# Layout of Q and K and the place of two router dot products in a cross-attention and mixture-of-experts kernel

## The chip, the cores and the metric

The kernel runs on one core of a Trainium2 chip. The metric is the device time of one execution in microseconds; 4018.38 us is the median of three runs of the kernel before (4016.29 to 4018.84).

## What is computed

64 sequences of 128 tokens with 512 features go through one layer: cross-attention to 128 context rows of 256 features (16 heads of 128), then a mixture of 8 experts of which each token takes two. All of it is float32.

```python
# attention, x + attn(layernorm(x), ctx)
q = rmsnorm((xn @ Wq).reshape(B, 128, 16, 128), gq)     # norm over the 128 of a head
k = rmsnorm((ctx @ Wk).reshape(B, 128, 16, 128), gk)
v = (ctx @ Wv).reshape(B, 128, 16, 128)
attn = softmax(einsum('bqhd,bkhd->bhqk', q, k) / sqrt(128))
x = x + einsum('bhqk,bkhd->bqhd', attn, v).reshape(B, 128, 2048) @ Wo
# experts, x + moe(layernorm(x))
logits = xn @ router_w.T                                 # 8 per token
w = softmax(top2(logits))
x = x + sum over the two experts e of  w_e * (silu(gate_e) * up_e) @ w2_e
```

## The kernel before

**Stages.** The program has three: two attention passes of eight heads each, and the expert stage. The second attention pass also normalizes the result and routes (`route` is true there): it computes the eight logits of every token and writes the lists of tokens by expert. The expert stage walks over 135 tiles of 128 rows taken from those lists.

**Units.** An attention pass runs over units of one sequence and four heads, so two units a sequence (even: `j == 0`, odd: `j == 1`) and 128 units a pass. Each engine has its own queue, written by hand in the function `unit(u, it, n)` of that engine, and the steps of one unit are spread over several calls: at call `u` TensorE makes K, V and Q of unit `u`, the scores of unit `u - 2`, and attention times V and the output product of unit `u - 3`. The order on TensorE is K, attention times V, scores, V, (the transposes of x in the first pass, two small count products in the second), Q, output product, transposes of p. Semaphores name what each step waits for. All products of activations and weights are made from three float32r matmuls of high and low parts (lines 661 to 663).

**Q and K on their way to the scores.** ScalarE sums the squares of K and Q by head (`squares`, line 783), VectorE makes 1/rms from it in five small steps (`norm_step`, lines 865 to 874). The scale of Q goes into the exponential (`sscale`). K's scale and both gain vectors go into K: GpSimd multiplies `rs` of K by `gq * gk` (line 1101), VectorE multiplies `ps_k` by it (line 1041). Both are turned by VectorE in blocks of 32x32 (`turn`, line 988), sent to memory by SyncE (`send`) and fetched back with the blocks exchanged (`fetch`, line 561: four DMAs), which gives `qT` and `kT` with the head's 128 features on the partitions. `qT` has the order (block, row, head), `kT` the order (block, head, row). TensorE loads `qT[:, m.s, :, :, h]` as the stationary operand of the scores and streams `kT` (line 712).

**Softmax.** VectorE takes the maximum (line 1010) and makes the bias; ScalarE makes four exponentials with their sums (line 828); VectorE inverts the sums, GpSimd scales p (line 1109), TensorE transposes p (line 754), ScalarE copies pT (line 849).

**Router.** The logits are eight dot products over 512 features, each one VectorE instruction with an accumulated output (line 908), dealt out over five places of two units (`LOGITS`, `logits_of`). `choose` then ranks them; `count` and `enter` place the tokens.

**GpSimd** also splits the context into high and low parts (`split_c`) and the expert weights (`ew_h`, `ew_l`), and issues the indirect stores to the lists.

Of the kernel before, what the change touches and what calls it, by code (L numbers as in the profile page):

```python
# [28 lines left out]
P = 128  # L29
# [64 lines left out]
def build(nc, x, ctxT, Wq, Wk, Wv, Wo, gq, gk, router_w, w1T, w2T, out):  # L94
# [31 lines left out]
    with ExitStack() as keep:  # L126
# [46 lines left out]
        with ExitStack() as att:  # L173
# [51 lines left out]
            q_blocks, qT = sb("q_blocks", [P, 2, 4, 32, 4]), sb("qT", [P, 2, 4, 32, 4])  # L225
            k_blocks, kT = sb("k_blocks", [P, 2, 4, 4, 32]), sb("kT", [P, 2, 4, 4, 32])
# [4 lines left out]
            g_rows = sb("g_rows", [P, 3, P])  # L231
            logits = sb("logits", [P, E])
            best = sb("best", [P, E])
# [16 lines left out]
            with nc.Block() as block:  # L250
                with ExitStack() as ctx:
# [29 lines left out]
                    @block.vector  # L281
                    def _(dve):
                        nc.vector.memset(eps[:, :], RMS_EPS)
                        nc.vector.memset(ss[:, :], 1.0)
                        nc.vector.memset(one[:, :, :], 1.0)
                        nc.vector.memset(ones_b[:, :], 1.0)

                        nc.vector.memset(pad[:, :, 0:1], 2 * T)
                        nc.vector.memset(pad[:, :, 1:2], 0)
                        dve.wait_ge(g_in, 32)  # L290
                        nc.vector.tensor_tensor(g_rows[:, 2, :], g_rows[:, 0, :], g_rows[:, 1, :], ALU.mult
                                                ).then_inc(setup_done, 1)

                    @block.sync
                    def _(sp):
                        for i, g in enumerate((gq, gk)):
                            sp.dma_start(g_rows[:, i, :], g.rearrange("(o d) -> o d", o=1).broadcast_to([P, D])
                                         ).then_inc(g_in, 16)
# [85 lines left out]
            def attention_pass(ctx, pass_, route):  # L384
# [64 lines left out]
                if first_pass:  # L449
# [9 lines left out]
                k_turned, q_turned, k_factor = sems("k_turned q_turned k_factor")  # L459
# [3 lines left out]
                norm_step, max_done, bias_done, k_scaled, rden_done, o_lo = sems(  # L463
                    "norm_step max_done bias_done k_scaled rden_done o_lo")
# [5 lines left out]
                if route:  # L470


                    ln2_step, route_step, logits_done, gap_done, mask_done, gap_exp, counts_mm = sems(
                        "ln2_step route_step logits_done gap_done mask_done gap_exp counts_mm")
                    xn2_stored, entered = sems("xn2st0 xn2st1"), sems("ent0 ent1")
# [8 lines left out]
                LOGITS = (range(0, 1), range(1, 2), range(2, 5), range(5, 6), range(6, 8))  # L484
# [27 lines left out]
                def _(sp):  # L512
# [81 lines left out]
                    def unit(u, it, n):  # L594
# [30 lines left out]
                        if there(u, 1):  # L625
                            fetch(Quad(it, n - 1), q_moved, q_sent, qT, q_here)
# [28 lines left out]
                def _(pe):  # L655
# [31 lines left out]
                    def unit(u, it, n):  # L687
# [17 lines left out]
                        if there(u, 2):  # L705

                            m = Quad(it, n - 2)
                            wait(pe, q_here[m.s], (m.before + 1) * 64)
                            wait(pe, k_here[m.s], (m.before + 1) * 64)
                            wait(pe, exp_done, u - 2)  # L710
                            for h in range(4):
                                mm = pe.matmul(ps_s[:, h * P:(h + 1) * P].rearrange("p (i r) -> p i r", i=4),  # L712
                                               qT[:, m.s, :, :, h].rearrange("p i r -> p (i r)"),
                                               kT[:, m.s, :, h, :], start=True, stop=True)
                            mm.then_inc(s_mm, 1)
# [47 lines left out]
                def _(act):  # L763
# [35 lines left out]
                    def unit(u, it, n):  # L799
                        j, ahead = n % 2, seq(it, n // 2 + 1)  # L800
                        if there(u):
                            wait(act, k_mm, u + 1)
                            wait(act, norm_step, u * NORM)
                            squares(ps_k, 0, k_sq)
# [16 lines left out]
                        if there(u, 2):  # L821

                            wait(act, bias_done, u - 1)
# [32 lines left out]
                def _(dve):  # L856
# [47 lines left out]
                    def logits_of(q, part):  # L904
                        if part == 4:
                            dve.wait_ge(logits_done, q.b * len(LOGITS) + part)
# [9 lines left out]
                    def choose(q):  # L916
# [3 lines left out]
                        dve.wait_ge(logits_done, (q.b + 1) * len(LOGITS))  # L920
                        this = logits[:, :].rearrange("p (e o) -> p e o", o=1).broadcast_to([P, E, E])
# [68 lines left out]
                    def unit(u, it, n):  # L990
                        j, ahead = n % 2, seq(it, n // 2 + 1)
                        if there(u, 1):

                            wait(dve, q_sq, u)
                            m = Quad(it, n - 1)
                            turn(ps_q[:, :], m, q_blocks[:, m.s, :, :, :].rearrange("p j r h -> p h j r"), q_sent
                                 ).then_inc(q_turned, 1)
# [10 lines left out]
                        if there(u, 2):  # L1008
                            wait(dve, s_mm, u - 1)
                            nc.vector.tensor_reduce(smax[:, :], heads4(ps_s[:, :]), AX, ALU.max).then_inc(max_done, 1)  # L1010
                            wait(dve, max_done, u - 1)
                            nc.vector.scalar_tensor_tensor(out=sbias[:, :], in0=smax[:, :], scalar=-1.0,  # L1012
                                                           in1=sscale[:, n % 2, :], op0=ALU.mult, op1=ALU.mult
                                                           ).then_inc(bias_done, 1)
# [24 lines left out]
                        if there(u):  # L1039
                            wait(dve, k_factor, u + 1)  # L1040
                            nc.vector.tensor_tensor(k_sb[:, :], ps_k[:, :], k_sb[:, :], ALU.mult
                                                    ).then_inc(k_scaled, 1)
# [36 lines left out]
                def _(pool):  # L1079
# [13 lines left out]
                    def unit(u, it, n):  # L1093
                        j, ahead, routed = n % 2, seq(it, n // 2 + 1), seq(it, n // 2 - 4)
                        if j == 0 and there(u) and ahead.there:
                            split_c(ahead)
                        if there(u):

                            pool.wait_ge(norm_step, (u + 1) * NORM)
                            wait(pool, k_turned, u)  # L1100
                            nc.gpsimd.tensor_tensor(  # L1101
                                heads4(k_sb[:, :]), over_heads(rs[:, 0:4]),
                                g_rows[:, 2:3, :].broadcast_to([P, 4, P]), ALU.mult).then_inc(k_factor, 1)
# [292 lines left out]
```

## Time and profile before

| what | value |
|---|---|
| median of the runs | 4018.38 us |
| profiled execution | 4022.37 us |
| its span in the profile | 4020.5 us |
| TensorE busy | 3908.8 us (97%) |
| TensorE weight loads | 3421.5 us (85%) |
| VectorE busy | 2580.8 us (64%) |
| ScalarE busy | 1857.2 us (46%) |
| GpSimd busy | 1358.5 us (34%) |
| granted clock of TensorE, mean | 0.987 |

The profile is one execution, so what is worked out from it is set against its own span first and against the median after that. The first attention pass ends near 1540 us, the second near 3065 us, and the expert stage takes the rest. Busy time is the union of an engine's instructions; weight loads overlap matmuls.

### The profile page before, as it was taken

The numbers are of one execution on the slowest core, as the hardware profiler recorded it, in microseconds if no ns is written. First come the engines' busy times: TensorE is split into PE (matmuls) and PEld (weight loads), VectorE is DVE, ScalarE is ACT, GpSimd is POOL, SyncE is SP. The second block draws the span as 40 slices with busy tenths as digits, with TensorE's granted clock in tenths as the row PEclk, the third lists the DMA queues.
The fourth block names the chain that finished last, engine by engine and source line by source line (L and its number), as shares of the span: only waits on it lengthen the run. The fifth ranks groups of instructions, "written<-read, shape, count | busy, mean of one in ns | idle before, by whom it ended". The sixth has DMA issues, their size and how long they took to land. (4 is left out here: it accounts for less than half of the span.)

```text
span 4020.5 us, 82101 instructions
## 1 busy us (share of the span) xinstructions
PE 3908.8 (97%) x20132; PEld 3421.5 (85%) x20133; DVE 2580.8 (64%) x7321; ACT 1857.2 (46%) x8156; POOL 1358.5 (34%) x1310
## 2 busy tenths in 40 slices
PE   7999999999999996999999999999996999999999
PEld 5888888888888885888888888888885999999998
DVE  5555555555555554899999999999996333333333
ACT  5555555555555554555555555555552222222222
POOL 2232232322223321333333333333332333333333
PEclk9999999999999998999999999999997999999999
DMA  6555555555555555555555555555554655555543
GB/s 202 174 171 184 173 169 177 173 173 180 180 173 169 179 163 184 157 164 162 167 167 164 171 162 160 169 162 170 167 161 142 137 120 117 116 103 112 98 74 55
DMA packets 600209, 623.27 MB, mean 155 GB/s; under 512 B 88143, under 2 KB 395599, under 8 KB 600016
## 3 DMA queue, kind: packets, MB, share of 16 engines
q1 hardware_dynamic: 546368, 555.08, 44.1%
q0 software_dynamic: 34336, 67.28, 9.3%
q10 hardware_dynamic: 19440, 0.15, 0.2%
q8 instruction: 29, 0.48, 0.1%
q14 instruction: 36, 0.29, 0.0%
HBM read 337.12 MB, written 288.76 MB: 156 GB/s over the span
## 5 line engine op out<-in xcount | busy, mean ns | idle before, releaser
L1101 POOL TENSOR_TENSOR k_sb<-rs,g_rows 128x512 f32<-128x512 f32 x256 | 266.2, 1040 | 1757.1 <-DVE rs L874 1757.1
L828 ACT ACTIVATE p_sb<-ps_s,sbias,sscale 128x128 f32<-128x128 f32 x1024 | 455.1, 455 | 445.2 <-DVE sbias L1012 445.2
L712 PE MATMUL ps_s<-kT,qT 128*128 128x128 f32 x2048 | 520.1, 398 | 25.8 <-DMA qT<-q_moved 25.8
L712 PEld LDWEIGHTS ps_s<-kT,qT 128*128 128x128 f32 x2048 | 497.7, 328 | 27.3 <-DMA qT<-q_moved 27.3
L661 PE MATMUL ps_q<-slots,xT_h 128*128 128x512 f32 x1024 | 412.4, 403 | 0.5 <-DVE xT_l L901 0.3
L908 DVE SCALAR_TENSOR_TENSOR ln_room<-x_rows,w_raw 128x512 f32<-128x512 f32 x512 | 409.8, 826 | 2.4
L661 PE MATMUL ps_y<-slots 128*128 128x512 f32 x1024 | 401.6, 392 | 9.4 <-DVE slots L1017 9.4
L663 PE MATMUL ps_y<-slots 128*128 128x512 f32 x1024 | 401.6, 392 | 0.0
L662 PE MATMUL ps_y<-slots 128*128 128x512 f32 x1024 | 400.8, 391 | 0.0
L663 PE MATMUL ps_q<-slots,xT_l 128*128 128x512 f32 x1024 | 400.2, 391 | 0.0
L662 PE MATMUL ps_q<-slots,xT_h 128*128 128x512 f32 x1024 | 400.1, 391 | 0.0
L849 ACT ACTIVATE pT<-ps_pt 128x512 f32<-128x512 f32 x256 | 153.2, 598 | 501.4 <-PE ps_pt L754 489.8
L1218 POOL DMA_INDIRECT out<-yw,meta x135 | 213.1, 1578 | 481.0 <-DVE yw L1279 442.7
L783 ACT ACTIVATE junk_act<-ps_k 128x128 f32<-128x128 f32 x1024 | 268.8, 277 | 222.3 <-PE ps_k L663 222.3
L783 ACT ACTIVATE junk_act<-ps_q 128x128 f32<-128x128 f32 x1024 | 268.9, 277 | 210.1 <-PE ps_q L663 210.1
L1109 POOL TENSOR_TENSOR p_sb<-p_sb,rden 128x512 f32<-128x512 f32 x256 | 267.1, 1043 | 239.1 <-DVE rden L1038 239.1
L988 DVE STREAM_TRANSPOSE q_blocks<-ps_q 128x512 f32<-128x512 f32 x256 | 283.1, 1106 | 47.1 <-DVE ss L883 18.7
L1010 DVE TENSOR_REDUCE smax<-ps_s 128x4 f32<-128x512 f32 x256 | 177.0, 691 | 209.2 <-PE ps_s L712 202.9
L1288 DVE TENSOR_TENSOR hid<-ps_u,sg 128x352 f32<-128x352 f32 x135 | 70.8, 524 | 373.5 <-issue 330.6
L703 PEld LDWEIGHTS ps_o<-pT,v_sb 128*128 128x128 f32 x2048 | 267.3, 191 | 26.1 <-ACT pT L849 6.2
L703 PE MATMUL ps_o<-pT,v_sb 128*128 128x128 f32 x2048 | 270.3, 275 | 4.1 <-ACT pT L849 4.1
L661 PE MATMUL ps_k<-slots,cT_h 128*128 128x512 f32 x512 | 225.3, 440 | 19.1 <-POOL slots L1088 10.2
(170 smaller groups left out, 9737.8 us busy)
## 6 DMA issues: line engine op xcount, KB each, us to landing
k_moved<-k_blocks SPq DMA_DIRECT2D x256, 256.0 KB, 2.1
q_moved<-q_blocks SPq DMA_DIRECT2D x256, 256.0 KB, 2.1
kT<-k_moved SPq DMA_DIRECT2D x1024, 64.0 KB, 2.1
qT<-q_moved SPq DMA_DIRECT2D x1024, 64.0 KB, 2.3
slots<-w_parts SPq DMA_DIRECT2D x64, 352.0 KB, 3.8
ln_room<-in_x SPq DMA_DIRECT2D x64, 256.0 KB, 2.9
c_in<-in_ctxT SPq DMA_DIRECT2D x128, 128.0 KB, 3.3
xT_parts<-xT_h SPq DMA_DIRECT2D x64, 256.0 KB, 2.2
```

Source lines behind the costliest of these rows:

```text
L661: pe.matmul(out_, a_h, b_h, start=start and i == 0, stop=False)
L662: pe.matmul(out_, a_h, b_l, start=False, stop=False)
L663: mm = pe.matmul(out_, a_l, b_h, start=False, stop=stop and i == len(terms) - 1)
L703: four(lambda c: pe.matmul(ps_o[:, c], v_sb[:, (n - 3) % VB, c], pT[:, c], start=True, stop=True)).then_inc(o_mm, 1)
L712: mm = pe.matmul(ps_s[:, h * P:(h + 1) * P].rearrange("p (i r) -> p i r", i=4), qT[:, m.s, :, :, h].rearrange("p i r -> p (i r)"), kT[:, m ...
L783: ins = nc.scalar.activation(junk_act[:, at + h, :], ps[:, h * P:(h + 1) * P], ACT.Square, accum_out=ss[:, at + h:at + h + 1])
L828: ins = nc.scalar.activation(p_sb[:, c], ps_s[:, c], ACT.Exp, bias=sbias[:, h:h + 1], scale=sscale[:, n % 2, h:h + 1], accum_out=den[:, h: ...
L908: ins = nc.vector.scalar_tensor_tensor(out=junk_dve[:, e % 4, :], in0=xn2[:, q.s, :], scalar=1.0, in1=rw_b[:, e, :], op0=ALU.mult, op1=ALU ...
L988: return nc.vector.transpose(blocks, rows.rearrange("p (h j c) -> p h j c", h=4, j=4))
L1101: nc.gpsimd.tensor_tensor(heads4(k_sb[:, :]), over_heads(rs[:, 0:4]), g_rows[:, 2:3, :].broadcast_to([P, 4, P]), ALU.mult).then_inc(k_fact ...
L1109: nc.gpsimd.tensor_tensor(heads4(p_sb[:, :]), heads4(p_sb[:, :]), over_heads(rden[:, :]), ALU.mult).then_inc(p_scaled, 1)
L1218: pool.indirect_dma_start(out=out[:, :], out_offset=bass.IndirectOffsetOnAxis(ap=meta[:, n, 0:1], axis=0), in_=yw[:, n % ROWS_IN, :], in_o ...
```

## The change

The diff has two parts, each with the moves that belong to it.

- Q is turned into the same order as K, (block, head, row), and fetched into `q_parts`. A new step at the head of ScalarE's unit copies it into `qT` with the order (head, block, row) and multiplies it by the gain `gq * gk`, which now lies as one number on each partition (`gqk`). TensorE waits for that copy (`q_packed`) instead of the fetch. K's scale `rs` is applied by four copies of ScalarE from `ps_k` to `k_sb`, between the exponentials and the copy of V; GpSimd's factor and VectorE's multiply are gone.
- Of the eight logits, VectorE keeps six. GpSimd multiplies the normalized rows by the router's last two rows into `last_two` (128 x 2 x 512) at the head of its even units; ScalarE sums them with two copies that accumulate, after the exponentials of even units; `choose` waits for that (`summed`).

The semaphores `max_done` and `bias_done` become one, `max_step`, with two counts a unit.

```diff
-            q_blocks, qT = sb("q_blocks", [P, 2, 4, 32, 4]), sb("qT", [P, 2, 4, 32, 4])
-            k_blocks, kT = sb("k_blocks", [P, 2, 4, 4, 32]), sb("kT", [P, 2, 4, 4, 32])
+            q_blocks, k_blocks = (sb(f"{n}_blocks", [P, 2, 4, 4, 32]) for n in "qk")
+            q_parts, kT = (sb(n, [P, 2, 4, 4, 32]) for n in ("q_parts", "kT"))
+            qT = sb("qT", [P, 4, 4, 32])
...
-            g_rows = sb("g_rows", [P, 3, P])
+            gqk = sb("gqk", [P, 4])
+            last_two = sb("last_two", [P, 2, DIM])
...
-                            sp.dma_start(g_rows[:, i, :], g.rearrange("(o d) -> o d", o=1).broadcast_to([P, D])
-                                         ).then_inc(g_in, 16)
+                            sp.dma_start(gqk[:, i:i + 1], g.rearrange("(p o) -> p o", o=1)).then_inc(g_in, 16)
...
-                LOGITS = (range(0, 1), range(1, 2), range(2, 5), range(5, 6), range(6, 8))
+                LOGITS = (range(0, 1), range(1, 2), range(2, 4), range(4, 5), range(5, 6))
...
-                            wait(pe, q_here[m.s], (m.before + 1) * 64)
+                            wait(pe, q_packed, u - 1)
...
-                                               qT[:, m.s, :, :, h].rearrange("p i r -> p (i r)"),
+                                               qT[:, h, :, :].rearrange("p i r -> p (i r)"),
...
+                        if there(u, 2):
+                            m = Quad(it, n - 2)
+                            wait(act, q_here[m.s], (m.before + 1) * 64)
+                            wait(act, s_mm, u - 2)
+                            nc.scalar.activation(qT.rearrange("p h i r -> p i h r"), q_parts[:, m.s, :, :, :], ACT.Copy,
+                                                 scale=gqk[:, 2:3]).then_inc(q_packed, 1)
...
+                        if route and j == 0 and there(u, 6):
+                            q = seq(it, n // 2 - 3)
+                            act.wait_ge(products, q.b + 1)
+                            wait(act, mask_done, q.b)
+                            for e in range(2):
+                                ins = nc.scalar.activation(last_two[:, e, :], last_two[:, e, :], ACT.Copy,
+                                                           accum_out=logits[:, 6 + e:7 + e])
+                            ins.then_inc(summed, 1)
                         if there(u):
+                            wait(act, norm_step, (u + 1) * NORM)
+                            wait(act, k_turned, u)
+                            for h in range(4):
+                                c = slice(h * P, (h + 1) * P)
+                                ins = nc.scalar.activation(k_sb[:, c], ps_k[:, c], ACT.Copy, scale=rs[:, h:h + 1])
+                            ins.then_inc(k_scaled, 1)
...
-                            turn(ps_q[:, :], m, q_blocks[:, m.s, :, :, :].rearrange("p j r h -> p h j r"), q_sent
+                            turn(ps_q[:, :], m, q_blocks[:, m.s, :, :, :].rearrange("p j h r -> p h j r"), q_sent
...
-                            wait(dve, k_factor, u + 1)
-                            nc.vector.tensor_tensor(k_sb[:, :], ps_k[:, :], k_sb[:, :], ALU.mult
-                                                    ).then_inc(k_scaled, 1)
...
+                        if route and j == 0 and there(u, 6):
+                            q = seq(it, n // 2 - 3)
+                            pool.wait_ge(ln2_step, (q.b + 1) * LN)
+                            wait(pool, summed, q.b)
+                            nc.gpsimd.tensor_tensor(last_two[:, :, :], xn2[:, q.s:q.s + 1, :].broadcast_to([P, 2, DIM]),
+                                                    rw_b[:, 6:8, :], ALU.mult).then_inc(products, 1)
                         if j == 0 and there(u) and ahead.there:
                             split_c(ahead)
-                        if there(u):
-                            pool.wait_ge(norm_step, (u + 1) * NORM)
-                            wait(pool, k_turned, u)
-                            nc.gpsimd.tensor_tensor(
-                                heads4(k_sb[:, :]), over_heads(rs[:, 0:4]),
-                                g_rows[:, 2:3, :].broadcast_to([P, 4, P]), ALU.mult).then_inc(k_factor, 1)
```

## Rows read from the trace of the kernel before

**Rows 1.** Busy time by stretch, both passes: busy us (instructions), then TensorE's granted clock.

```profile
60.00:1530.00 1470.00, 1465.40 (x7278) 1268.38 (x7277) 814.80 (x2067) 799.74 (x3697) 430.59 (x435) 1.00 0.55 175
1600.00:3030.00 1430.00, 1427.12 (x7057) 1225.53 (x7056) 1302.24 (x4220) 762.65 (x3647) 531.21 (x551) 1.00 0.53 164
```

**Rows 2.** Waits of VectorE, 1900 to 3000 us: total us, times, longest.

```profile
DVE smax L1010 <- PE ps_s L712: 0.3, 1, 0.3
```

**Rows 3.** Timeline of TensorE, first and last transposes of p by pass: start, length.

```profile
54.24 0.60 PE L754 MATMUL ps_pt<-ident,p_sb 128*128 128x128 f32 x4
...
1533.34 0.60 PE L754 MATMUL ps_pt<-ident,p_sb 128*128 128x128 f32 x4
...
1586.24 0.60 PE L754 MATMUL ps_pt<-ident,p_sb 128*128 128x128 f32 x4
...
3056.76 0.60 PE L754 MATMUL ps_pt<-ident,p_sb 128*128 128x128 f32 x4
```

**Rows 4.** Timeline of the weight loads, one unit of the first pass.

```profile
1000.19 0.19 PEld L661 LDWEIGHTS ps_k<-slots,cT_h 128*128 128x128 f32 x1
...
1001.47 1.09 PEld L703 LDWEIGHTS ps_o<-pT,v_sb 128*128 128x128 f32 x8
1002.47 1.94 PEld L712 LDWEIGHTS ps_s<-kT,qT 128*128 128x128 f32 x8
1004.32 0.21 PEld L661 LDWEIGHTS ps_v<-slots,cT_h 128*128 128x128 f32 x1
```

**Rows 5.** Groups by line and shape: busy us, mean ns, idle time before.

```profile
L712 PEld LDWEIGHTS ps_s<-kT,qT 128*128 128x128 f32 x2048 | 497.7, 328 | 27.3 <-DMA qT<-q_moved 27.3
L828 ACT ACTIVATE p_sb<-ps_s,sbias,sscale 128x128 f32<-128x128 f32 x1024 | 455.1, 455 | 445.2 <-DVE sbias L1012 445.2
...
L988 DVE STREAM_TRANSPOSE q_blocks<-ps_q 128x512 f32<-128x512 f32 x256 | 283.1, 1106 | 47.1 <-DVE ss L883 18.7 <-DVE token L962 17.3 <-ACT junk_act L783 4.6
...
L783 ACT ACTIVATE junk_act<-ps_k 128x128 f32<-128x128 f32 x1024 | 268.8, 277 | 222.3 <-PE ps_k L663 222.3
L703 PEld LDWEIGHTS ps_o<-pT,v_sb 128*128 128x128 f32 x2048 | 267.3, 191 | 26.1 <-ACT pT L849 6.2
...
L988 DVE STREAM_TRANSPOSE k_blocks<-k_sb 128x512 f32<-128x512 f32 x256 | 182.3, 712 | 30.8
...
L1041 DVE TENSOR_TENSOR k_sb<-ps_k,k_sb 128x512 f32<-128x512 f32 x256 | 170.6, 666 | 25.1 <-POOL k_sb L1101 25.1
...
L834 ACT ACTIVATE v_sb<-ps_v 128x512 f32<-128x512 f32 x256 | 154.1, 602 | 0.1
```

**Rows 6.** Fetch of q, even unit of the second pass; median landing; the next score loads.

```profile
2514.71 2.06 SPq L561 DMA_DIRECT2D qT<-q_moved  x4
...
qT<-q_moved SPq DMA_DIRECT2D x1024, 64.0 KB, 2.3
...
2520.36 1.94 PEld L712 LDWEIGHTS ps_s<-kT,qT 128*128 128x128 f32 x8
```

**Rows 7.** Timeline, same unit: GpSimd's factor for K, two dot products of VectorE.

```profile
2513.69 1.04 POOL L1101 TENSOR_TENSOR k_sb<-rs,g_rows 128x512 f32<-128x512 f32 x1 [5.80 <-DVE rs L874]
...
2513.72 1.55 DVE L908 SCALAR_TENSOR_TENSOR ln_room<-x_rows,w_raw 128x512 f32<-128x512 f32 x1
...
2517.37 0.68 DVE L908 SCALAR_TENSOR_TENSOR ln_room<-x_rows,w_raw 128x512 f32<-128x512 f32 x1
```

**Rows 8.** Timeline of VectorE, second pass: maxima of the scores and K's transposes.

```profile
2499.79 0.69 DVE L1010 TENSOR_REDUCE smax<-ps_s 128x4 f32<-128x512 f32 x1
...
2504.91 0.71 DVE L988 STREAM_TRANSPOSE k_blocks<-k_sb 128x512 f32<-128x512 f32 x1
...
2511.43 0.69 DVE L1010 TENSOR_REDUCE smax<-ps_s 128x4 f32<-128x512 f32 x1
...
2516.08 0.71 DVE L988 STREAM_TRANSPOSE k_blocks<-k_sb 128x512 f32<-128x512 f32 x1
...
2522.74 0.69 DVE L1010 TENSOR_REDUCE smax<-ps_s 128x4 f32<-128x512 f32 x1
```

More of the change, by code:

```diff
@@ L290, in _ @@
                         dve.wait_ge(g_in, 32)
-                        nc.vector.tensor_tensor(g_rows[:, 2, :], g_rows[:, 0, :], g_rows[:, 1, :], ALU.mult
-                                                ).then_inc(setup_done, 1)
+                        nc.vector.tensor_tensor(gqk[:, 2:3], gqk[:, 0:1], gqk[:, 1:2], ALU.mult).then_inc(setup_done, 1)
                     @block.sync
@@ L457, in attention_pass @@
                     "k_sq q_sq v_out rs_ln rs_guess exp_done pt_out o_hi")
-                k_turned, q_turned, k_factor = sems("k_turned q_turned k_factor")
+                k_turned, q_turned, q_packed = sems("k_turned q_turned q_packed")
                 q_sent, k_sent = sems("q_sent k_sent")
                 q_here, k_here = (sems(f"{n}0 {n}1") for n in ("q_here", "k_here"))
-                norm_step, max_done, bias_done, k_scaled, rden_done, o_lo = sems(
-                    "norm_step max_done bias_done k_scaled rden_done o_lo")
+                norm_step, max_step, k_scaled, rden_done, o_lo = sems(
+                    "norm_step max_step k_scaled rden_done o_lo")
                 y_added, = sems("y_added")
@@ L470, in attention_pass @@
                 if route:
-                    ln2_step, route_step, logits_done, gap_done, mask_done, gap_exp, counts_mm = sems(
-                        "ln2_step route_step logits_done gap_done mask_done gap_exp counts_mm")
+                    ln2_step, route_step, logits_done, gap_done, mask_done, gap_exp, counts_mm, products, summed = sems(
+                        "ln2_step route_step logits_done gap_done mask_done gap_exp counts_mm products summed")
                     xn2_stored, entered = sems("xn2st0 xn2st1"), sems("ent0 ent1")
@@ L625, in unit @@
                         if there(u, 1):
-                            fetch(Quad(it, n - 1), q_moved, q_sent, qT, q_here)
+                            fetch(Quad(it, n - 1), q_moved, q_sent, q_parts, q_here)
                         if there(u):
@@ L821, in unit @@
                         if there(u, 2):
-                            wait(act, bias_done, u - 1)
+                            wait(act, max_step, (u - 1) * 2)
                             wait(act, pt_mm, u - 2)
@@ L904, in logits_of @@
                     def logits_of(q, part):
-                        if part == 4:
+                        if part in (2, 4):
                             dve.wait_ge(logits_done, q.b * len(LOGITS) + part)
@@ L920, in choose @@
                         dve.wait_ge(logits_done, (q.b + 1) * len(LOGITS))
+                        dve.wait_ge(summed, q.b + 1)
                         this = logits[:, :].rearrange("p (e o) -> p e o", o=1).broadcast_to([P, E, E])
@@ L1009, in unit @@
                             wait(dve, s_mm, u - 1)
-                            nc.vector.tensor_reduce(smax[:, :], heads4(ps_s[:, :]), AX, ALU.max).then_inc(max_done, 1)
-                            wait(dve, max_done, u - 1)
+                            nc.vector.tensor_reduce(smax[:, :], heads4(ps_s[:, :]), AX, ALU.max).then_inc(max_step, 1)
+                            wait(dve, max_step, (u - 2) * 2 + 1)
                             nc.vector.scalar_tensor_tensor(out=sbias[:, :], in0=smax[:, :], scalar=-1.0,
                                                            in1=sscale[:, n % 2, :], op0=ALU.mult, op1=ALU.mult
-                                                           ).then_inc(bias_done, 1)
+                                                           ).then_inc(max_step, 1)
                         if there(u, 3):
```

## The prediction, made before the changed kernel was run

> **What bounds the kernel now.** I read the table of stretches first. In a stretch of each attention pass TensorE is busy 1465.40 of 1470 us and 1427.12 of 1430 us, at a granted clock of 1.00, that is 2.4 GHz [rows 1]. Idle time of other engines is therefore no loss. VectorE is the engine to look at next: 814.80 us (55%) in the first pass, 1302.24 us (91%) in the second [rows 1]. The waits say what that means: in 1100 us of the second pass VectorE waited for TensorE's scores once, for 0.3 us [rows 2]. So the second pass has two engines at their end at once, and a gain on TensorE counts there only as far as VectorE follows.
>
> Next come the units. The transposes of p close each unit's TensorE work; between the first and the last of a pass lie 127 units: (1533.34 - 54.24)/127 = 11.65 us in the first pass, (3056.76 - 1586.24)/127 = 11.58 us in the second [rows 3]. A pair of units (one sequence) is 23.29 and 23.16 us.
>
> Inside a unit I look at the weight loads. Eight loads and matmuls of 128x128 make attention times V, and eight of the same shape make the scores. The first block takes 1002.47 - 1001.47 = 1.00 us, the second 1004.32 - 1002.47 = 1.85 us [rows 4]. The mean load is 191 ns in the one and 328 ns in the other, over 2048 each [rows 5]. Rows of both blocks are read at the same clock; what differs in the code is that v_sb's 128 columns lie side by side while qT's lie four elements apart, because the head is its innermost index.
>
> **The change part by part.** *Packed Q.* With qT head-contiguous the score loads look like v_sb's, so I price the block at 1.00: 1.85 - 1.00 = 0.85 us off each of 256 units, 218 us if all of it reaches the end. The bounds: 0 if the step is not the cause, and 0.90 (230 us) if the block ends slightly sooner still. I take 0.85, because of the two blocks only the layout of the stationary operand differs in size or kind; kT's four runs of 32 columns stay, and if they also slow it, about half would be left.
>
> The price is one ScalarE copy of 128x512 per unit at the head of its queue. Plain ones take 602 ns [rows 5]; this one has a scale from a tile. The exponential has two such operands and takes 455 ns where the square of the same 128x128 has none and takes 277 ns [rows 5], 89 ns each; so 0.69 us. It lies between the copy of pT and the squares of K, while TensorE is in K and in attention times V: hidden, if q_parts has landed. In an even unit of the second pass the four fetches issue from 2514.71 to 2516.77 and take 2.3 us to land, so the last is there near 2518.7, and the next scores start loading at 2520.36 [rows 6]. Margin 1.6 us, less 0.69 for the copy, less up to 0.85 because units get shorter while SyncE's issue train does not: still just above zero, and Q is turned earlier (below), so I cost it at nothing. Behind the copy stand the squares of K, the output copy and the exponentials; without this cover each late us is a us of TensorE per pair.
>
> *K scaled by ScalarE.* GpSimd loses 1.04 us a unit [rows 7] and VectorE a multiply of 666 ns [rows 5]. ScalarE gains four 128x128 copies with a scale from a tile: between 0.277 (the square's length) and 0.455 (the exponential's) each, estimate 0.30 since such copies overlap, so 1.2 us between 1.1 and 1.8, in front of the copy of V, the squares of Q and the copy of pT. TensorE's next K waits for it.
>
> *Q's transpose.* It writes runs of 32 instead of a step of four. K's, which does that already, takes 712 ns, Q's 1106 [rows 5]; the other difference is that Q's reads PSUM. I take 0.39 us off, bounds 0 and 0.39.
>
> *Two dot products.* VectorE loses two per pair, 0.68 us each when nothing holds them [rows 7]. GpSimd gets one product of 128x1024, twice its 1.04 us piece, 2.08 us, at the head of an even unit. ScalarE gets two summed copies of 128x512 at about 0.60 and a read-out, 1.25 us a pair, between the exponentials and K's scaling.
>
> *First pass.* ScalarE's load there rises from 799.74/1470 [rows 1], 12.7 us a pair, by 2 x (0.69 + 1.2) to 16.5 of 21.6. VectorE falls. So TensorE still ends last: 128 x 0.85 = 109 us.
>
> *Second pass.* TensorE alone would need 23.16 - 1.70 = 21.46 a pair. The other chain runs from one maximum of the scores to the next: even to odd 2522.74 - 2511.43 = 11.31, odd to even 2511.43 - 2499.79 = 11.64; K's transpose starts 4.65 after the first and 5.12 after the second [rows 8]. In the changed kernel K's transpose waits for ScalarE: 0.69 for the maximum, 4 x 0.455 for the exponentials, about 0.3 between, so 2.8; then in an even unit 1.25 for the sums and 1.2 for K, with a last hop 5.35. That is 0.70 later than now, and behind it one dot product (0.68) and 0.39 of Q's transpose are gone: 10.95. In an odd unit 2.8 + 1.2 + 0.1 = 4.1, 1.0 sooner; a dot product and 0.39 are gone behind it: 9.55. Against that stands GpSimd's product.
>
> A dot product took 1.55 us instead of 0.68 where it began with GpSimd's factor for K, which ran from 2513.69 for 1.04 us [rows 7]. So a GpSimd piece holds VectorE's two-input instruction for as long as it lasts; the piece that is removed did so in every unit, the new one does so once a pair for up to 2.08 us. The product begins after p is scaled in the odd unit, where VectorE has a dot product and the small routing steps: 0 to 2.08, taken as 0.5, since only some of those steps have two SBUF inputs. The Trainium skill ("SBUF - State Buffer", Who interferes with whom) states the rule behind it: VectorE with two SBUF inputs and GpSimd share a port pair under an exclusive lock, and the later one blocks for the whole instruction; the row agrees. By that rule at its worst, 64 products cost up to 133 us and the pass would gain next to nothing.
>
> Sum of the chain: 10.95 + 9.55 + 0.5 = 21.0 a pair, just under TensorE's 21.46. With two chains that close I let 0.1 a pair be lost: 23.16 - 21.56 = 1.60, x 64 = 102 us.
>
> *Ends.* The copy enters the chain of the first scores of each pass, where TensorE waits for q anyway: 0.69 in four units, 3 us. In the drain two dot products less give about 1 back; the routing's tail waits for GpSimd and ScalarE instead. I take +4, bounds -1 and +6. The load of gq and gk turns into single elements; VectorE's next step waits for the larger load of x, which hides it, and without that cover it is one landing, some 2.3 us as for q [rows 6]. The expert stage is untouched.
>
> Sum: -109 - 102 + 4 = -207. The span of 4020.5 becomes 3813.5; the profiled execution took 1.9 more than its span, 4022.4, and the median of the runs is 4.0 below that execution: 3811 us.
>
> **The rivals.** *The second pass stays with VectorE and ScalarE.* Each of three bounds, taken alone, would do it: Q's transpose staying at 1.1 us adds 0.78 a pair (21.8), K's copies at 0.455 add 1.24 (22.2), the product blocking all of 2.08 adds 1.58 (22.6). The pass then gives 88 to 37 us instead of 102: 3825 to 3876. Two of them together reach past 23.16 and leave about the first pass's gain, 3913 and more; I hold that for unlikely and stretch the range only to 3892. For it: VectorE never waits there now, and ScalarE's sums and K copies stand in line ahead of K's transpose. Against it: 3.5 us of VectorE work a pair and two old blocks of GpSimd leave.
>
> *The loads get no faster, so the change does not do what it says.* If 328 ns has another cause than the step, TensorE's block stays and only the 23.16 of the second pass could fall, by its 0.1 or so: 4005 to 4030. If kT's runs carry half of it: 109 less, 3913. The Trainium skill ("SBUF - State Buffer", Door 1: The DMA port swizzle, the note on cachelines) gives 16-byte lines and calls a step of four fp32 still free; by that figure qT's step costs nothing and this is the case. The two load rows, 328 against 191 for one shape, speak for the other half of that note, that an access on a new line each time pays.
>
> *Slower: the packing copy gates the unit.* Before, only TensorE waited for q's fetch; now ScalarE waits with everything behind it. It decides if the fetch lands later than 2.5 us into a unit, in units of both passes: the copy of 0.69 then ends more than the saved 0.85 behind the due time of the scores, 1002.47 - 1000.19 = 2.3 [rows 4]. Landing at 3.0 would make each unit 0.5 longer: 4150. Against it: the landing near 2518.7 is 1.6 ahead of the loads now.
>
> **How the numbers follow.** The forecast (all of the first pass, most of the second) 0.64, its own range 3788 to 3835; the second pass bound by the other chain 0.23; no faster loads 0.04, half 0.05; gated and slower 0.04. Both upper cases together hold more than 0.8, so the range is 3788 to 3892. 0.2% (8 us) is about what a measurement of this kernel can tell from no change: faster 0.92, same 0.04, slower 0.04.
>
> **What would show it.** The score loads near 190 ns and the block near 1.0 us; the first pass's unit at 10.8 us with TensorE busy over 99%. Pairs of the second pass at 21.5; a wait of TensorE for the copy of pT or for q_packed there, or VectorE without idle time, is the first rival. K's four copies on ScalarE near 0.37 us each; Q's transpose at 0.71 to 0.75. The routing steps stretched beside the product show the lock. The forecast is wrong if the loads stay above 300 ns, or if ScalarE waits for q_parts in most units.

## The result and the profile after

| what | before | after |
|---|---|---|
| median of the runs | 4018.61 us (4016.29 to 4028.22, four runs) | 3906.53 us (3902.11 to 3907.28, four runs) |
| ratio, 95% interval | | 0.9714 [0.9697, 0.9732] |
| span of the profiled execution | 4020.5 us | 3904.6 us |
| granted clock of TensorE, mean | 0.987 | 0.982 |

The kernel is 2.9% faster. The forecast was 3811 us with a range of 3788 to 3892, so 95 us are missing and the time lies outside the range. To find them I take the stretches of the changed kernel first, with the columns of [rows 1].

```profile
60.00:1400.00 1340.00, 1336.55 (x7252) 1141.71 (x7251) 678.12 (x1931) 989.87 (x4308) 303.19 (x310) 1.00 0.61 191
...
1600.00:2700.00 1100.00, 1026.20 (x5378) 856.38 (x5377) 876.54 (x2968) 784.86 (x3445) 425.05 (x378) 0.98 0.52 164
```

TensorE is still busy all of the first pass (1336.55 of 1340 us). In the second it now is idle for 74 of 1100 us; before it was idle for next to nothing [rows 1]. VectorE is busy 80% there and no longer 91%. So nothing is "full" in the second pass any more: something waits in a ring. The transposes of p (start, length) give the size, as in [rows 3].

```profile
52.92 0.60 PE L754 MATMUL ps_pt<-ident,p_sb 128*128 128x128 f32 x4
...
1405.70 0.60 PE L754 MATMUL ps_pt<-ident,p_sb 128*128 128x128 f32 x4
...
1458.76 0.60 PE L754 MATMUL ps_pt<-ident,p_sb 128*128 128x128 f32 x4
...
2937.48 0.66 PE L754 MATMUL ps_pt<-ident,p_sb 128*128 128x128 f32 x4 [0.56 <-POOL p_sb L1130]
```

| part of the span | before | after | change | forecast |
|---|---|---|---|---|
| up to the first transposes | 54.24 | 52.92 | -1.3 | in the +4 |
| first pass, 127 units | 1479.10 | 1352.78 | -126.3 | -109 |
| between the passes | 52.90 | 53.06 | +0.2 | in the +4 |
| second pass, 127 units | 1470.52 | 1478.72 | +8.2 | -102 |
| after it | 963.74 | 967.12 | +3.4 | in the +4 |
| sum | 4020.50 | 3904.60 | -115.9 | -207 |

The first pass gives more than forecast, 10.65 us a unit, and the second gives nothing at all: 11.64 us a unit where it had 11.58. The gap lies in one term: the second pass falls short by 110 us, of which the first pass makes good 17. That the score loads became faster is seen in one unit of the first pass (start, length; compare [rows 4]).

```profile
1007.27 1.09 PEld L703 LDWEIGHTS ps_o<-pT,v_sb 128*128 128x128 f32 x8
...
1008.28 0.97 PEld L712 LDWEIGHTS ps_s<-kT,qT 128*128 128x128 f32 x8
...
1009.17 0.19 PEld L661 LDWEIGHTS ps_v<-slots,cT_h 128*128 128x128 f32 x1
```

The score block takes 1009.17 - 1008.28 = 0.89 us instead of 1.85. The groups (busy us, mean ns of one, idle time before and its end) price the rest; [rows 5] has those of before.

```profile
L853 ACT ACTIVATE k_sb<-ps_k,rs 128x128 f32<-128x128 f32 x1024 | 293.5, 383 | 6.6 <-DVE rs L897 6.6
...
L712 PEld LDWEIGHTS ps_s<-kT,qT 128*128 128x128 f32 x2048 | 255.4, 196 | 130.6 <-ACT qT L806 130.3
...
L806 ACT ACTIVATE qT<-q_parts,gqk 128x512 f32<-128x512 f32 x256 | 183.6, 717 | 151.8 <-DMA q_parts<-q_moved 151.4
...
L1012 DVE STREAM_TRANSPOSE q_blocks<-ps_q 128x512 f32<-128x512 f32 x256 | 182.8, 714 | 46.8 <-DVE ss L906 18.7 <-DVE token L986 17.2 <-ACT junk_act L783 5.1
...
L1121 POOL TENSOR_TENSOR last_two<-x_rows,w_raw 128x1024 f32<-128x1024 f32 x64 | 167.1, 2611 | 9.3 <-DVE x_rows L911 9.3
...
L976 DVE CUSTOM_DVE_ANT_0 rt<-rt 128x8 f32<-128x8 f32 x128 | 135.1, 1091 | 2.2
...
L844 ACT ACTIVATE last_two<-last_two 128x512 f32<-128x512 f32 x128 | 79.7, 633 | 4.5 <-POOL last_two L1121 4.5
```

Two rows stand out. A routing step of VectorE on 8 elements takes 1091 ns in the mean. And the packing copy of Q (L806) stood idle for 151 us until q_parts landed. In the waits of the second pass, 1700 to 2900 us (total us, times, longest), the same two engines show, one behind the other:

```profile
PE ps_s L712 <- ACT qT L806: 80.3, 51, 3.5
...
ACT qT L806 <- DMA q_parts<-q_moved: 113.7, 52, 3.9
...
DVE k_blocks L1012 <- ACT k_sb L853: 122.0, 103, 2.1
```

1200 us hold 103 units. TensorE waited 51 times for the copy, and the copy 52 times for q: in every second unit, the even one. One pair in the timeline (start, length, and in brackets the idle time before) shows why q is late.

```profile
2412.72 0.72 DVE L1012 STREAM_TRANSPOSE q_blocks<-ps_q 128x512 f32<-128x512 f32 x1 [0.59 <-DVE token L986]
...
2413.47 0.33 SPq L553 DMA_DIRECT2D q_moved<-q_blocks  x1
...
2418.80 2.04 SPq L561 DMA_DIRECT2D q_parts<-q_moved  x4
...
2423.63 0.72 ACT L806 ACTIVATE qT<-q_parts,gqk 128x512 f32<-128x512 f32 x1 [1.73 <-DMA q_parts<-q_moved]
...
2424.40 1.16 PE L712 MATMUL ps_s<-kT,qT 128*128 128x128 f32 x8 [1.29 <-ACT qT L806]
...
2425.67 0.69 DVE L1034 TENSOR_REDUCE smax<-ps_s 128x4 f32<-128x512 f32 x1
...
2431.51 0.17 DVE L976 CUSTOM_DVE_ANT_0 rt<-rt 128x8 f32<-128x8 f32 x1
...
2431.59 2.39 POOL L1121 TENSOR_TENSOR last_two<-x_rows,w_raw 128x1024 f32<-128x1024 f32 x1
...
2431.60 2.41 DVE L976 CUSTOM_DVE_ANT_0 rt<-rt 128x8 f32<-128x8 f32 x1
...
2435.54 0.72 DVE L1012 STREAM_TRANSPOSE q_blocks<-ps_q 128x512 f32<-128x512 f32 x1
```

Read from top to bottom this is a ring that closes on itself. VectorE turns Q; SyncE sends it, but has K's fetch and five other transfers in its queue before it fetches q 5.3 us later; the copy, the scores and the maximum follow; VectorE then works through its own queue to the routing steps, and only behind those comes the turn of the next even unit's Q. From turn to turn: 2435.54 - 2412.72 = 22.82 us. GpSimd's product starts just as the second of two equal routing steps is due, and that step takes 2.41 us where the first took 0.17. (In the pair before, the product begins 1.1 us ahead of the steps, and the first of them takes 1.76 us, again until the product ends.) What it loses here, the whole ring loses.

A second loss hangs on the ring: the granted clock of TensorE falls from 2.4 to 1.2 GHz for a short stretch. The wait for the copy in one pair, and the stretch behind it (columns as in the first fence):

```profile
2378.37 2.07 PE L712 MATMUL ps_s<-kT,qT 128*128 128x128 f32 x8 [3.50 <-ACT qT L806]
...
2378.50:2381.70 3.20, 3.20 (x12) 2.91 (x13) 1.30 (x4) 1.97 (x11) 0.00 (x0) 0.50 0.23 67
```

The eight score products take 2.07 us here, at the lower clock, and 1.16 us in the pair shown above. From 1600 to 2800 us each fall follows one of TensorE's waits for the copy, though not each wait is followed by a fall. Of the 63 pairs of the second pass 16 have such a stretch; they take 25.6 us in the mean, the 47 others 22.6. In the kernel before it is 3 pairs, and the others take 23.0. So the waits themselves leave a pair at 22.6 instead of the forecast 21.56, and up to 16 x 3.0 = 48 us (an estimate on the high side, as the pairs behind a slow one are often shorter) come with the lower clock, which no sum of the prediction had.

### The profile page after: what moved, and what is told of

Its sections match the earlier page's. It is cut to its first block and busy times, and to the rows that moved or that the text cites. A ratio compares the mean times of both kernels' runs of the same rounds, so it can differ in the third digit from the quotient of the medians.

```text
span 3904.6 us, 84102 instructions
## 1 busy us (share of the span) xinstructions
PE 3699.1 (95%) x20132; PEld 3191.8 (82%) x20133; DVE 2286.3 (59%) x6809; ACT 2331.0 (60%) x9692; POOL 1251.2 (32%) x1118
## 5 line engine op out<-in xcount | busy, mean ns | idle before, releaser
L712 PE MATMUL ps_s<-kT,qT 128*128 128x128 f32 x2048 | 284.9, 283 | 117.7 <-ACT qT L806 117.6
L712 PEld LDWEIGHTS ps_s<-kT,qT 128*128 128x128 f32 x2048 | 255.4, 196 | 130.6 <-ACT qT L806 130.3
L1012 DVE STREAM_TRANSPOSE k_blocks<-k_sb 128x512 f32<-128x512 f32 x256 | 180.3, 704 | 212.0 <-ACT k_sb L853 212.0
L853 ACT ACTIVATE k_sb<-ps_k,rs 128x128 f32<-128x128 f32 x1024 | 293.5, 383 | 6.6 <-DVE rs L897 6.6
L783 ACT ACTIVATE junk_act<-ps_q 128x128 f32<-128x128 f32 x1024 | 278.4, 320 | 21.9 <-PE ps_q L663 21.9
L806 ACT ACTIVATE qT<-q_parts,gqk 128x512 f32<-128x512 f32 x256 | 183.6, 717 | 151.8 <-DMA q_parts<-q_moved 151.4
L931 DVE SCALAR_TENSOR_TENSOR ln_room<-x_rows,w_raw 128x512 f32<-128x512 f32 x384 | 263.2, 698 | 2.4
L783 ACT ACTIVATION_READ_ACCUMULATOR junk_act<-ps_q 128x1 f32 x1024 | 248.9, 252 | 0.0
```

The source lines that it names most:

```text
L783: ins = nc.scalar.activation(junk_act[:, at + h, :], ps[:, h * P:(h + 1) * P], ACT.Square, accum_out=ss[:, at + h:at + h + 1])
L853: ins = nc.scalar.activation(k_sb[:, c], ps_k[:, c], ACT.Copy, scale=rs[:, h:h + 1])
L931: ins = nc.vector.scalar_tensor_tensor(out=junk_dve[:, e % 4, :], in0=xn2[:, q.s, :], scalar=1.0, in1=rw_b[:, e, :], op0=ALU.mult, op1=ALU ...
```

## The experiments

Three theories stood at the start. **A:** the product holds VectorE's two-input routing steps, and that delay goes round the ring into every pair. **B:** ScalarE's line is too long: its sums stand in front of K's copies and so of K's transpose. **C:** the hold is beside the point; q is late because SyncE fetches it behind other transfers. The ratio is always that to the kernel before, measured beside it.

### Each half alone

The first takes the router's half away; all eight dot products are VectorE's again, in the places of before.

```
-     nc.gpsimd.tensor_tensor(last_two..., rw_b[:, 6:8, :], ALU.mult).then_inc(products, 1)
-     ins = nc.scalar.activation(last_two..., ACT.Copy, accum_out=logits[:, 6 + e:7 + e])
-     dve.wait_ge(summed, q.b + 1)
- LOGITS = (range(0, 1), range(1, 2), range(2, 4), range(4, 5), range(5, 6))
+ LOGITS = (range(0, 1), range(1, 2), range(2, 5), range(5, 6), range(6, 8))
```

> The changed kernel without its router part: VectorE makes all eight dot products again, GpSimd has no product, ScalarE no sums; Q, K and the packing copy stay as changed. Theory A (GpSimd's product holds VectorE's two-input routing steps, so Q is turned late and the packing copy gets q late): the stall of the second pass goes although VectorE has 1.4 us more a pair; pairs of 21.3 to 21.9 us instead of 23.3, time 3785 to 3830 us. Theory B (ScalarE's line of sums, K copies and squares is too long in even units): half of the line is gone, 3830 to 3865. Theory C (q's fetch stands too far back in SyncE's queue, whatever the product does): 3880 to 3906.

Measured: 3816.19 us, 0.9501 [0.9485, 0.9517], as theory A had it. VectorE does 1.4 us more a pair and the kernel is 90 us faster than with the router's half. The second adds that half alone to the kernel before.

> The kernel before with the router part alone (and the two semaphores of the maximum as one): GpSimd's product and ScalarE's sums, Q and K as before. TensorE's score loads stay at 328 ns. Theory A: the routing steps are held for 2 us here too, Q is turned later, but TensorE has 1.6 us of margin for the fetch and VectorE loses 1.4 us of work a pair: 4005 to 4035. Theory B: ScalarE has no K copies and no packing here, so nothing is late: 4005 to 4020. Theory C: the fetch has its margin here: 4005 to 4020.

Measured: 4162.39 us, 1.0355 [1.0337, 1.0372], slower than every theory allowed: 143 us, or 2.2 a pair. In 1700 to 2700 us the group of the routing step, and TensorE's wait for q, which goes straight into qT here:

```profile
L963 DVE CUSTOM_DVE_ANT_0 rt<-rt 128x8 f32<-128x8 f32 x80 | 63.5, 830 | 1.4
```

```profile
PE ps_s L713 <- DMA qT<-q_moved: 53.8, 36, 2.7
```

36 waits in 40 pairs: the same ring, without any packing copy in it. The ring is therefore not made by the copy; the router's half closes it by itself. The lower clock has its part here too: 30 of 63 pairs have a stretch at 1.2 GHz and take 26.8 us in the mean, the others 24.3, which is still 1.3 more than the 23.0 of before.

### The product made short, and fetched around

Here the product takes 8 of the 512 columns of each expert; the rest of the tile is zero, so two of the eight logits are not the dot products. All instructions and waits stay.

```
- nc.gpsimd.tensor_tensor(last_two[:, :, :], xn2[...].broadcast_to([P, 2, DIM]), rw_b[:, 6:8, :], ...
+ nc.gpsimd.tensor_tensor(last_two[:, :, 0:8], xn2[..., 0:8].broadcast_to([P, 2, 8]), rw_b[:, 6:8, 0:8], ...
```

> The changed kernel with GpSimd's product cut to 8 of each 512 columns, so that two of the eight logits are not the dot products; ScalarE's two sums keep their full size and every wait stays. Theory A: without the long product the routing steps run through, Q is turned about 2 us earlier, TensorE's waits for the packing copy go: pairs of 21.2 to 21.6, 3775 to 3800 us. Theory B: ScalarE's line is as long as before: 3885 to 3906. Theory C: q is turned earlier, but if the queue's order sets the landing little changes: 3870 to 3906.

Measured: 3803.67 us, 0.9468 [0.9453, 0.9484]. The routing step in 1700 to 2700 us, and TensorE's wait in 1700 to 2800:

```profile
L977 DVE CUSTOM_DVE_ANT_0 rt<-rt 128x8 f32<-128x8 f32 x92 | 13.2, 180 | 1.6
```

```profile
PE ps_s L713 <- ACT qT L807: 22.5, 25, 1.9
```

103 us come back from the product's length alone, with ScalarE's sums and SyncE's order as they were; that is 4 us short of theory A's range and far from the other two. The step falls from 1091 to 180 ns; two steps a pair make 2 x 0.91 x 64 = 117 us if all of it reaches the end. Only 2 of 63 pairs have a stretch at the lower clock now, where it was 16. The next run leaves the product and moves q's four fetches in SyncE's queue, right behind K's.

```
  fetch(Quad(it, n - 1), k_moved, k_sent, kT, k_here)
+ fetch(Quad(it, n - 1), q_moved, q_sent, q_parts, q_here)
  ...
- fetch(Quad(it, n - 1), q_moved, q_sent, q_parts, q_here)
```

> The changed kernel with one move in SyncE's queue: q's four fetches right behind K's four, ahead of the loads of x, the context and the residual and the two stores. q lands some 2.5 us earlier in even units. Theory C, and theory A as far as the late turn acts through the fetch alone: TensorE's waits for the packing copy go, 3775 to 3810. Theory B: ScalarE's line is as long as before, 3885 to 3906. If A acts through VectorE's own lateness as well: 3810 to 3860.

Measured: 3841.31 us, 0.9561 [0.9545, 0.9577]. The waits in 1700 to 2800 us:

```profile
ACT qT L805 <- DMA q_parts<-q_moved: 1.1, 3, 0.6
...
DVE k_blocks L1011 <- ACT k_sb L852: 118.9, 99, 2.1
...
PE ps_o L702 <- ACT pT L871: 16.8, 49, 0.4
```

The wait for q is gone (1.1 us instead of 105.8 in the same stretch of the changed kernel) and 65 us with it; the lower clock is left in 1 of 63 pairs. But VectorE still waits for K's copies once a unit, and TensorE now waits for pT in every pair: I took this for a second ring, from the maximum over exponentials, sums and K's copies to K's transpose, which the run after next tests.

Without the router's half, the early fetch:

> The changed kernel without its router part and with q's fetch right behind K's. Theory A (a closed chain per pair: Q's turn in an even unit, its fetch, the packing copy, the odd unit's scores, their maximum, the routing steps, Q's turn again): without the product and with 2.5 us off the fetch that chain is far below TensorE's; TensorE is the bound, 3775 to 3795. Rival B (the chain through ScalarE: maximum, exponentials, K copies, K's transpose, dot products, maximum, which the early fetch does not touch and which here carries eight dot products): it stays where the same kernel with the late fetch is, 3805 to 3820.

Measured: 3765.52 us, 0.9366 [0.9350, 0.9382]. Its second pass, with the columns of the first fence:

```profile
1600.00:2700.00 1100.00, 1098.86 (x5938) 929.29 (x5937) 936.60 (x3493) 803.31 (x3595) 352.10 (x367) 1.00 0.57 181
```

The time is 10 us below theory A's range, and rival B is refuted. TensorE is busy 1098.86 of 1100 us: with both causes out of the way the second pass too runs at TensorE's pace, and what is left of it is TensorE's own work.

### The sums, and the product cut up

ScalarE's sums are moved behind the squares of Q, past K's copies and V's (fetch early as well).

```
-     [the two summed copies]      # between the exponentials and K's four copies
      ...
      squares(ps_q, 4, q_sq)
+     [the two summed copies]
```

> The changed kernel with q's fetch early and ScalarE's two sums moved behind the squares of Q in the same unit; product and lock as in the changed kernel. Theory B (with the early fetch, ScalarE's sums ahead of the K copies bound the pair, since K's transpose waits 2.4 us for them in every even unit): 1.2 us a pair come back, 3770 to 3785 with TensorE as the floor, at most 3800 if the copy of pT becomes late instead. Theory A (what is left is VectorE held by GpSimd's product for 2.3 us in the odd unit's routing steps): 3825 to 3845, no change against the early fetch alone.

Measured: 3790.62 us, 0.9429 [0.9413, 0.9445], 51 us under the early fetch alone. In 1700 to 2800 us VectorE waits for K's copies half as long:

```profile
DVE k_blocks L1011 <- ACT k_sb L843: 59.1, 102, 0.9
```

So B is right about this second ring, once the first is opened. Next, with SyncE's order and the sums as in the changed kernel, the same product in eight pieces:

```
- nc.gpsimd.tensor_tensor(last_two[:, :, :], ...).then_inc(products, 1)
+ for e in range(2):
+     for c in range(0, DIM, P):
+         ins = nc.gpsimd.tensor_tensor(last_two[:, e, c:c + P], xn2[:, q.s, c:c + P],
+                                       rw_b[:, 6 + e, c:c + P], ALU.mult)
+ ins.then_inc(products, 1)
```

> The changed kernel with GpSimd's product of 128x1024 cut into eight products of 128x128 in the same place; nothing else. Theory A in the form that one GpSimd instruction holds VectorE's two-input instruction until that one instruction ends: the routing steps slip in between the pieces, each held 0.3 us at most, and most of the stall goes, 3800 to 3835. Rival: what counts is that GpSimd is reading at all, or ScalarE's line and the queue's order; eight pieces last as long or longer, 3895 to 3920.

Measured: 3813.36 us, 0.9484 [0.9468, 0.9500]. The groups in 1700 to 2700 us:

```profile
L1123 POOL TENSOR_TENSOR last_two<-x_rows,w_raw 128x128 f32<-128x128 f32 x364 | 187.9, 549 | 0.0
...
L976 DVE CUSTOM_DVE_ANT_0 rt<-rt 128x8 f32<-128x8 f32 x92 | 20.6, 259 | 1.6
```

GpSimd now needs 187.9 / 364 x 8 = 4.1 us for what took 2.61, and the kernel is 93 us faster: VectorE slips in between two pieces (259 ns instead of 1091). It was not the amount of GpSimd's work that cost, but how long one of its instructions lasts.

All three together (pieces, early fetch, late sums):

> The changed kernel with all three: the product in eight pieces, q's fetch early, the sums behind the squares of Q. Theories A and B together: no chain but TensorE's is left in the second pass, pairs of 21.2 to 21.4 us, 3765 to 3785. If a third thing binds (the copy of pT behind the late sums, or p's scaling behind the pieces on GpSimd): 3790 to 3815.

Measured: 3766.1 us, 0.9365 [0.9350, 0.9381]. It equals the kernel without the router's half (3765.52), so that half then costs nothing and brings nothing. These two are the fastest versions, 140 us under the changed kernel.

### The early fetch on the other kernels

The kernel before with the router's half and the early fetch:

> The kernel before with the router part alone and q's fetch right behind K's. The router part alone made it 143 us slower. Theory A (the held routing steps act through the closed chain of Q's turn, fetch, scores, maximum): the early fetch takes 2.5 us a pair out of that chain and leaves what VectorE loses by itself, 22.95 a pair now plus 2.2 held less 1.4 of dot products, so 23.2 to 23.9 a pair: 4015 to 4070. Rival: the loss is VectorE's time alone and the fetch has no part: 4140 to 4165.

Measured: 4062.57 us, 1.0110 [1.0093, 1.0127]. 100 of the 143 us come back, with the routing steps held as long as there (829 ns against 830). What went are TensorE's waits for q (0.2 us from 1700 to 2800 us, 61.0 without the early fetch) and the lower clock behind them (2 of 63 pairs instead of 30). The dot products of VectorE from 1700 to 2700 us, and TensorE's main wait from 1700 to 2800 us, show what is left:

```profile
L917 DVE SCALAR_TENSOR_TENSOR ln_room<-x_rows,w_raw 128x512 f32<-128x512 f32 x251 | 256.3, 1032 | 1.4
```

```profile
PE ps_pt L754 <- POOL p_sb L1126: 24.1, 45, 0.6
```

In every second pair the product falls on a dot product, which then takes 2.7 us. Six dot products of 1032 ns where eight of 830 ns stood, and two routing steps of 829 instead of 304 ns, give VectorE 0.6 us more a pair; the pair is 0.8 us longer (23.8 instead of 23.0), and VectorE's lateness reaches TensorE by way of the maximum, the exponentials and GpSimd's scaling of p. And the kernel before with the early fetch alone:

> The kernel before with nothing but q's fetch right behind K's. TensorE sets its end and the scores never waited for the fetch in the middle of a pass, so both theories expect no change there: 4005 to 4022. If the fetch was already part of what set the second pass, it is faster by more than 10 us.

Measured: 4011.47 us, 0.9984 [0.9974, 0.9994], ten runs. There the early fetch is worth 6 us, and not in the middle of a pass: the pairs behind the first five of the second pass take 23.0 us in both, the first five together 117.2 instead of 125.1. The order on SyncE by itself gains little, it covers what others delay.

### Is it the reading or the being busy?

The short product (again two of eight logits are not the dot products), followed by two fills on GpSimd that read nothing and keep it busy about as long:

```
+ nc.gpsimd.memset(last_two[:, :, 8:DIM], 0.0)
+ nc.gpsimd.memset(filler[:, :], 0.0).then_inc(products, 1)      # 128 x 1536 bf16
```

> The changed kernel with GpSimd's product cut to 8 of each 512 columns and two fills behind it that only write (1008 float32 and 1536 bfloat16 columns), so that GpSimd is busy about as long as with the product but reads nothing; two of the eight logits are not the dot products. If VectorE is held by what GpSimd reads: the routing steps run through and the time is that of the short product, 3795 to 3815. If VectorE is held by a busy GpSimd, reading or not: 3860 to 3906.

Measured: 3889.12 us, 0.9682 [0.9666, 0.9699]. By the time alone this would read "any busy GpSimd holds VectorE". One pair in the timeline, in which both routing steps begin inside the first fill, says otherwise:

```profile
2449.24 0.94 POOL L1125 MEMSET last_two<- 128x1008 f32 x1
...
2449.72 0.17 DVE L978 CUSTOM_DVE_ANT_0 rt<-rt 128x8 f32<-128x8 f32 x1
...
2449.82 0.16 DVE L978 CUSTOM_DVE_ANT_0 rt<-rt 128x8 f32<-128x8 f32 x1
...
2449.96 1.56 DVE L982 CAST entry<-token 128x2 uint32<-128x2 f32 x1
...
2450.12 1.37 POOL L1126 MEMSET filler<- 128x1536 bf16 x1
```

Every second pair is like this one; in the others the steps end just as the first fill begins, and say nothing of it. The groups in 1700 to 2700 us:

```profile
L982 DVE CAST entry<-token 128x2 uint32<-128x2 f32 x44 | 84.3, 1915 | 0.0
...
L978 DVE CUSTOM_DVE_ANT_0 rt<-rt 128x8 f32<-128x8 f32 x88 | 12.5, 180 | 1.5
```

The two-input step runs at 180 ns, as with the short product. What is held is the one-input conversion behind it: 1915 ns in the mean for two elements a partition (0.16 us in the kernel before), until both fills are over. My either-or was too coarse: a fill doesn't hold the one step but does hold the other, in the same ring and at nearly the same price, 3889.12 - 3803.67 = 85 us.

## Why the prediction was wrong, step by step

- **The failed step** is the second pass: "the product ... taken as 0.5, since only some of those steps have two SBUF inputs", in a sum of chains that had VectorE and ScalarE alone in it. The steps that were due have two inputs, and the one that meets the product is held until the product ends: two routing steps take 2.18 us a pair instead of 0.58, so the 0.5 was 1.6. The product itself takes 2.61 us and not 2 x 1.04 = 2.08. The pass gave +8 instead of -102, and the product's length alone is worth 103 us of that (3906.53 - 3803.67). The upper bound for the hold stood in the text (2.08 us, by the rule of the Trainium skill 133 us over 64 products); I chose the low end without a row that showed these steps under a product. The Trainium skill ("SBUF - State Buffer", Who interferes with whom) says that VectorE with two SBUF inputs contends with a GpSimd instruction that reads SBUF and not with one that only writes, that a cast can take the shared pair, and that whoever comes second blocks for the whole instruction. The trace agrees: 2.41 us beside the product, 0.17 and 0.16 us inside a fill, 1915 ns for the cast beside the fills. The cast was held longer than one instruction, until the second fill ended too.
- **The packing copy, "hidden, if q_parts has landed" and costed "at nothing"**, failed in the second pass with it. I compared the landing of q with the due time of the scores in one unit of before and found a margin; I didn't follow what sets the turn of Q, which is the end of VectorE's queue of the unit before, and so saw a margin where there is a ring. Without the router's half TensorE still waited for that copy 28 times from 1700 to 2800 us, and the early fetch was worth 3816.19 - 3765.52 = 51 us there:

```profile
PE ps_s L711 <- ACT qT L805: 28.4, 28, 1.9
```

- **The rivals.** The hold at its worst was the third bound of the first rival and the wait for q_parts was the third rival; each was priced alone, 3876 and 4150, and their meeting was not priced at all. (What was set aside as unlikely, "past 23.16", was two of the first rival's own bounds together; by its figures Q's transpose and K's copies together give 21.0 + 0.78 + 1.24 = 23.02 and stay below.) The hold and the wait are not two mishaps: the first causes the second. The sign of a wrong forecast that I named, ScalarE waiting for q_parts in most units, came in every second unit.
- **The score loads** were right in kind: 328 to 196 ns, where v_sb's took 191, so kT's runs carry next to nothing of it. The block was mis-sized: 0.89 us, not 1.00, so 0.96 is saved a unit, past the bound of 0.90, and the first pass gives 126 us, not 109. The rival that the loads get no faster is refuted. The Trainium skill ("SBUF - State Buffer", Door 1: The DMA port swizzle, the note on cachelines) has a figure that spoke for it, four fp32 of free step; the measurement decides for the other half of that note, a price for each access on a new line.
- **The priced instructions** hold: the packing copy 717 ns (0.69), the sums 2 x 633 ns (1.25 us), K's four copies 1.15 us back to back (1.2; 383 ns each, overlapped), Q's transpose 714 ns (1106 less 0.39). The ends gave +2 (+4).
- **The forecast's 3811** was nearly met by K's and Q's half alone, 3816. That is partly luck, since its first pass gives more than forecast and its second less, by the waits for q.

What stays open: the router's half with the early fetch still costs the kernel before 45 us (4062.57 against 4018.00). The held dot products and steps account for 0.6 of the 0.8 us a pair by their rows; that kernel was not run with the product in pieces, which would test it. How much of each gain comes from the waits themselves and how much from the lower clock behind them was not separated by a run either.

## What to carry to other kernels

Before you call a transfer or a copy hidden, follow its start back until you meet either the end of another engine's queue or the transfer itself: if the path comes back to itself, any delay on it is paid in every turn, and the margin of one unit says nothing. Work given to GpSimd was paid here by VectorE until GpSimd's instruction ended, wherever it met a step with two inputs, so give it in short pieces, or at a place where VectorE does something that it doesn't hold. When two engines are near their end, take each half of a change alone: here one half was worth 203 us and the other cost 90 of them.

## What the runs showed that I had not expected

- Moving q's four fetches ahead of five other transfers is worth 6 us in the kernel before, 51 without the router's half, 65 in the changed kernel and 100 in the kernel before with the router's half. The same edit has the price of the delay that it covers, with the lower clock that follows the waits.
- Eight products of 128x128 take GpSimd 4.1 us, one of 128x1024 2.61 us; the dearer form makes the faster kernel.
- With its 128 columns side by side the score block (0.89 us) is shorter than attention times V with the same shapes (1.01 us, 1008.28 - 1007.27).
- A fill by GpSimd, which reads nothing, holds a conversion of 128x2 elements on VectorE for 1.9 us, two fills long, and leaves a two-input step that begins inside it alone.
